# Experts of a top-capacity mixture: first layer of the next half expert before the second layer of the current one

### Which function is being tuned?

```python
x = L0_attn_x
xn = _layernorm(x, axis=-1)
x = x + _L0_attn_ref(xn, ...) + _L0_ffn_ref(xn, ...)

# _L0_ffn_ref: feat is xn as (8192, 256), E = 8, C = 1024, F = 1024
routed = feat[sort_by_expert].reshape(E, C, D)
h = layer_norm(routed, ln_g, ln_b)
h = jax.nn.gelu(jnp.einsum('ecd,edf->ecf', h, w1) + b1[:, None, :])
h = jnp.einsum('ecf,efd->ecd', h, w2) + b2[:, None, :]
out = routed + h        # then put back in the order of the tokens
```

### What was edited?

The second layer of unit n is preceded by the first layer of unit n + 1, on all engines. `hid` gets two sets, the gathered rows and the small statistics four buffers each (G = 4), and the gathers of unit n + 4 are issued behind the scatters of unit n. The turn of unit n + 2 stands behind chunk 1 of the second layer of unit n. The rounding and splitting of the next expert's first weights moves to the slot in which the current expert's first unit is in its second layer. At the start GpSimd issues the gathers of units 1 to 3 around the scales of units 0 and 1. Hunks that only replace `n % 2` by `n % G` are left out.

```diff
+    G = 4
...
         b1 = sb("b1", [P, E, NFC])
         b2 = [sb(f"b2_{i}", [P, D]) for i in range(2)]
         order = k["order_rows"]
-        g = [sb(f"g{u}", [P, CH, D]) for u in range(2)]
+        g = [sb(f"g{u}", [P, CH, D]) for u in range(G)]
         z = sb("z", [P, CH, D])
         nf = sb("nf", [P, KD, N])
         nT = [[sb(f"nT{u}{i}", [P, KD, N], F32R) for i in range(2)] for u in range(2)]
         act = [sb(f"act{i}", [P, N]) for i in range(UP)]
-        hid = [sb(f"hid{i}", [P, NFC, N], F32R) for i in range(2)]
+        hid = [[sb(f"hid{u}{i}", [P, NFC, N], F32R) for i in range(2)] for u in range(2)]
         y = [sb(f"y{u}", [P, CH, D]) for u in range(2)]
         st = sb("e_st", [P, CH, 6])
-        mv = [sb(f"e_mv{u}", [P, CH, 2]) for u in range(2)]
-        va = [sb(f"e_va{u}", [P, 2, CH]) for u in range(2)]
-        inv = [sb(f"e_inv{u}", [P, 2, CH]) for u in range(2)]
-        nm = [sb(f"e_nm{u}", [P, CH]) for u in range(2)]
-        zshift = [sb(f"e_zs{u}", [P, CH]) for u in range(2)]
-        xscale = [sb(f"e_xc{u}", [P, CH]) for u in range(2)]
-        xshift = [sb(f"e_xs{u}", [P, CH]) for u in range(2)]
+        mv = [sb(f"e_mv{u}", [P, CH, 2]) for u in range(G)]
+        va = [sb(f"e_va{u}", [P, 2, CH]) for u in range(G)]
+        inv = [sb(f"e_inv{u}", [P, 2, CH]) for u in range(G)]
+        nm = [sb(f"e_nm{u}", [P, CH]) for u in range(G)]
+        zshift = [sb(f"e_zs{u}", [P, CH]) for u in range(G)]
+        xscale = [sb(f"e_xc{u}", [P, CH]) for u in range(G)]
+        xshift = [sb(f"e_xs{u}", [P, CH]) for u in range(G)]
         one = sb("e_one", [P, CH])
         minus = sb("e_minus", [P, CH])
         up = [ctx.enter_context(nc.psum_tensor(f"up{i}", [P, N], F32)) for i in range(UP)]
...
             for ex in range(E):
                 load_b2(e, ex)
                 if ex + 1 < E:
+                    load_w1(e, ex + 1)
                     load_w2(e, ex + 1)
-                    load_w1(e, ex + 1)
             for u in range(2):
                 e.wait_ge(f_out[u], 16 * CH * E)
...
                 if n % U == 0 and fc % 2 == 0:
                     e.wait_ge(f_w2l, SPLITS * (n // U) + fc // 2 + 1)
             for i, (ph, pw) in enumerate(PRODUCTS):
-                ins = e.matmul(down[c % 2][:, 0:D], hid[ph][:, fc, c * P:(c + 1) * P], w2[pw][:, fc, :],
+                ins = e.matmul(down[c % 2][:, 0:D], hid[n % 2][ph][:, fc, c * P:(c + 1) * P], w2[pw][:, fc, :],
                                start=(fc == 0 and i == 0), stop=(fc == NFC - 1 and i == 2))
             if fc == NFC - 1:
                 ins.then_inc(f_dn, 1)
...
         def tensor_program(e):
             turn(e, 0, 0)
             turn(e, 0, 1)
+            for fc in range(NFC):
+                layer_up(e, 0, fc)
+                if fc == 5:
+                    turn(e, 1, 0)
+                    turn(e, 1, 1)
             for n in range(UNITS):
-                for fc in range(NFC):
-                    layer_up(e, n, fc)
-                for c in range(2):
-                    for fc in range(NFC - 1):
-                        layer_down(e, n, c, fc)
-                for c in range(2):
-                    layer_down(e, n, c, NFC - 1)
                 if n + 1 < UNITS:
-                    turn(e, n + 1, 0)
-                    turn(e, n + 1, 1)
-                for c in range(2, CH):
+                    for fc in range(NFC):
+                        layer_up(e, n + 1, fc)
+                for c in range(CH):
                     for fc in range(NFC):
                         layer_down(e, n, c, fc)
+                    if c == 1 and n + 2 < UNITS:
+                        turn(e, n + 2, 0)
+                        turn(e, n + 2, 1)
...
                          bias=b1[:, n // U, fc:fc + 1]).then_inc(f_act, 1)
             if fc % 2:
                 e.wait_ge(f_act, j + 1)
-                if n:
-                    e.wait_ge(f_dn, CH * n)
-                e.activation(hid[0][:, fc, :], act[fc % UP][:, :], ACT.Copy).then_inc(f_hh, 1)
+                if n >= 2:
+                    e.wait_ge(f_dn, CH * (n - 1))
+                e.activation(hid[n % 2][0][:, fc, :], act[fc % UP][:, :], ACT.Copy).then_inc(f_hh, 1)
         def scalar_program(e):
             for i in range(SPLITS):
...
             affine(e, 0, 0)
             affine(e, 0, 1)
             e.wait_ge(f_const, 16)
+            for fc in range(NFC):
+                gelu(e, 0, fc)
+                if fc == 2:
+                    scale_scalar(e, 1)
+                if fc == 5:
+                    affine(e, 1, 0)
+                    affine(e, 1, 1)
             for n in range(UNITS):
+                ex = n // U
                 for fc in range(NFC):
-                    gelu(e, n, fc)
+                    if n + 1 < UNITS:
+                        gelu(e, n + 1, fc)
                     if n % U == 0 and fc < SPLITS:
-                        round_w2(e, n // U, fc)
-                if n + 1 < UNITS:
-                    scale_scalar(e, n + 1)
-                if n % U and n + 1 < UNITS:
-                    for i in range(2):
-                        round_w1(e, n // U + 1, i)
-                if n + 1 < UNITS:
-                    affine(e, n + 1, 0)
-                    affine(e, n + 1, 1)
-                if n % U and n + 1 < UNITS:
-                    for i in range(2, 4):
-                        round_w1(e, n // U + 1, i)
+                        round_w2(e, ex, fc)
+                if n + 2 < UNITS:
+                    scale_scalar(e, n + 2)
+                    if n % U == 0:
+                        for i in range(SPLITS):
+                            round_w1(e, ex + 1, i)
+                    affine(e, n + 2, 0)
+                    affine(e, n + 2, 1)
...
         def moments(e, n, c):
             if c == 0:
-                e.wait_ge(f_g[n % 2], 16 * CH * (n // 2 + 1))
+                e.wait_ge(f_g[n % G], 16 * CH * (n // G + 1))
                 if n:
                     e.wait_ge(f_mv, n)
-            ins = e.bn_stats(st[:, c, :], g[n % 2][:, c, :])
+            ins = e.bn_stats(st[:, c, :], g[n % G][:, c, :])
             if c == CH - 1:
                 ins.then_inc(f_bn, 1)
         def aggregate(e, n):
             e.wait_ge(f_bn, n + 1)
-            if n >= 2:
-                e.wait_ge(f_std, 7 * (n - 1))
+            if n >= G:
+                e.wait_ge(f_std, 7 * (n - G + 1))
             for c in range(CH):
-                ins = e.bn_aggr(mv[n % 2][:, c, :], st[:, c, :])
+                ins = e.bn_aggr(mv[n % G][:, c, :], st[:, c, :])
             ins.then_inc(f_mv, 1)
         def scale_vector(e, n):
-            u = n % 2
+            u = n % G
             e.wait_ge(f_std, 7 * n + 4)
             if n:
                 e.wait_ge(f_turn, 2 * n)
...
                 e.wait_ge(f_hh, j // 2 + 1)
             else:
                 e.wait_ge(f_act, j + 1)
-                if n:
-                    e.wait_ge(f_dn, CH * n)
-                e.tensor_copy(hid[0][:, fc, :], act[fc % UP][:, :]).then_inc(f_hv, 1)
+                if n >= 2:
+                    e.wait_ge(f_dn, CH * (n - 1))
+                e.tensor_copy(hid[n % 2][0][:, fc, :], act[fc % UP][:, :]).then_inc(f_hv, 1)
                 e.wait_ge(f_hv, j // 2 + 1)
-            e.tensor_tensor(hid[1][:, fc, :], act[fc % UP][:, :], hid[0][:, fc, :].bitcast(F32), ALU.subtract).then_inc(f_hl, 1)
+            e.tensor_tensor(hid[n % 2][1][:, fc, :], act[fc % UP][:, :], hid[n % 2][0][:, fc, :].bitcast(F32),
+                            ALU.subtract).then_inc(f_hl, 1)
         def finish(e, n, c):
             u = n % 2
...
             e.wait_ge(f_base, CH * n + c + 1)
             if n >= 2:
                 e.wait_ge(f_out[u], 16 * CH * (n // 2))
-            e.scalar_tensor_tensor(y[u][:, c, :], down[c % 2][:, 0:D], xshift[u][:, c:c + 1], g[u][:, c, :],
+            e.scalar_tensor_tensor(y[u][:, c, :], down[c % 2][:, 0:D], xshift[n % G][:, c:c + 1], g[n % G][:, c, :],
                                    ALU.add, ALU.add).then_inc(f_y, 1)
         def vector_program(e):
...
             scale_vector(e, 0)
             split_n(e, 0, 0)
             split_n(e, 0, 1)
+            for c in range(CH):
+                moments(e, 1, c)
+            aggregate(e, 1)
             add_x(e, 0)
+            for fc in range(NFC):
+                split_hid(e, 0, fc)
+                if fc == 2:
+                    scale_vector(e, 1)
+                if fc == 5:
+                    split_n(e, 1, 0)
+                    split_n(e, 1, 1)
+            add_x(e, 1)
             for n in range(UNITS):
+                ex = n // U
                 for fc in range(NFC):
-                    split_hid(e, n, fc)
+                    if n + 1 < UNITS:
+                        split_hid(e, n + 1, fc)
                     if n % U == 0 and fc < SPLITS:
-                        split_w2(e, n // U, fc)
-                    if n + 1 < UNITS and 2 <= fc < CH + 2:
```

(82 more changed lines are left out.)

### What did one profiled run look like?

The page is one execution under the profiler, slowest core; times in us unless marked ns, Lnnn a source line. Parts: engine busy times, 40 slices in busy tenths (PEclk is TensorE's granted clock), DMA queues, the critical chain, the costliest instruction groups (busy, mean ns, idle before and its releaser), DMA issues. The chain is left out here.

```text
span 1168.4 us, 21144 instructions
## 1 busy us (share of the span) xinstructions
PE 1060.9 (91%) x7286; PEld 694.5 (59%) x7286; DVE 834.0 (71%) x1940; ACT 746.9 (64%) x966; POOL 724.7 (62%) x760
## 2 busy tenths in 40 slices
PE   3599999899999999999999998299999999999997
PEld 2445554444454445444444445188888888888887
DVE  6799896587778777778776795266675766667673
ACT  1187888678787878888888874155444445544542
POOL 3678878576766677676758521445556666556662
PEclk9799999999999999999999999599999999999999
DMA  3578678568575947786677740332432424244222
GB/s 116 121 174 177 182 163 164 109 136 153 154 144 112 188 120 156 126 176 132 147 144 164 144 91 19 133 104 45 114 90 60 122 46 122 46 113 110 42 44 28
DMA packets 84043, 138.18 MB, mean 118 GB/s; under 512 B 12496, under 2 KB 38352, under 8 KB 81872
## 3 DMA queue, kind: packets, MB, share of 16 engines
q1 hardware_dynamic: 55632, 103.84, 39.0%
q0 software_dynamic: 12288, 16.79, 8.8%
q10 hardware_dynamic: 16000, 15.99, 5.2%
HBM read 86.25 MB, written 50.33 MB: 117 GB/s over the span
## 5 line engine op out<-in xcount | busy, mean ns | idle before, releaser
L571 ACT ACTIVATE prob<-S 128x1024 f32<-128x1024 f32 x512 | 498.4, 1022 | 113.6 <-PE S L401 112.7
L416 PE MATMUL pv<-prob,v 128*17 128x512 f32 x2048 | 244.8, 595 | 1.8 <-DVE oT L715 1.7
L401 PE MATMUL S<-stq,stk 64*128 64x512 f32 x1024 | 197.6, 453 | 13.3 <-ACT prob L571 9.5
L1225 PE MATMUL dn<-w,hid 128*128 128x256 f32 x1536 | 193.9, 284 | 7.7 <-DVE hid L1391 7.4
L1225 PEld LDWEIGHTS dn<-w,hid 128*128 128x128 f32 x1536 | 188.0, 191 | 11.8 <-DVE hid L1391 10.1
L1213 PE MATMUL up<-nT,w 128*128 128x512 f32 x768 | 182.2, 397 | 13.2 <-DVE w L1327 10.8
L1213 PEld LDWEIGHTS up<-nT,w 128*128 128x128 f32 x768 | 146.1, 192 | 45.3 <-DVE w L1327 12.2
L1291 ACT ACTIVATE act<-up,b 128x512 f32<-128x512 f32 x128 | 87.9, 687 | 126.9 <-PE up L1213 125.3
L401 PEld LDWEIGHTS S<-stq,stk 64*128 64x128 f32 x1024 | 83.0, 184 | 135.7 <-ACT prob L571 107.4
L1452 POOL DMA_INDIRECT out<-y,order_rows x64 | 107.4, 1678 | 46.9 <-DVE y L1399 33.5
L1006 POOL TENSOR_TENSOR sq<-raw 128x512 f32<-128x512 f32 x64 | 66.5, 1040 | 92.3 <-DVE raw L682 61.9
(11 more groups left out here) (175 smaller groups left out, 1887.0 us busy)
## 6 DMA issues: line engine op xcount, KB each, us to landing
stk<-parts SPq DMA_DIRECT2D x192, 128.0 KB, 4.3
stq<-parts SPq DMA_DIRECT2D x192, 128.0 KB, 6.5
parts<-hi SPq DMA_DIRECT2D x64, 256.0 KB, 2.1
parts<-lo SPq DMA_DIRECT2D x64, 256.0 KB, 2.0
out<-ao ACTq DMA_DIRECT2D x32, 256.0 KB, 4.6
w1raw<-in_w SPq DMA_DIRECT2D x8, 1024.0 KB, 6.9
w2raw<-in_w SPq DMA_DIRECT2D x8, 1024.0 KB
xb<-in_x ACTq DMA_DIRECT2D x13, 512.0 KB, 4.6
```

The source lines that it names most:

```text
L401: ins = e.matmul(S[n % 2][:, h, :], stack["k"][u][64 * h:64 * h + 64, p, c * P:(c + 1) * P], stack["q"][u][64 * h:64 * h + 64, p, :], star ...
L416: ins = e.matmul(pv[32 * j:32 * j + VW, :], v[b % 2][:, c, 8 * u + 4 * g + j, :], prob[(2 * t + j // 2) % RING][:, j % 2, :], start=(c == ...
L571: e.activation(prob[n % RING][:, :, :], S[n % 2][:, :, :], ACT.Exp).then_inc(s_exp, 1)
L1225: ins = e.matmul(down[c % 2][:, 0:D], hid[ph][:, fc, c * P:(c + 1) * P], w2[pw][:, fc, :], start=(fc == 0 and i == 0), stop=(fc == NFC - 1 ...
```

### How long did it take before?

| what | before |
|---|---|
| median of 3 runs | 1173.84 us |
| the profiled execution's own time | 1170.18 us |
| its span in the profile | 1168.4 us |
| TensorE matmul (PE) busy | 1060.9 us (91%) |
| VectorE (DVE) busy | 834.0 us (71%) |
| ScalarE (ACT) busy | 746.9 us (64%) |
| GpSimd (POOL) busy | 724.7 us (62%) |
| PE busy from 776 to 1112 us (six stretches of 56 us) | 53.12, 52.63, 53.63, 52.35, 52.33, 52.95 us |
| PE busy from 1112 to 1168 us | 48.40 us |
| first matmul of the first unit's first layer | 756.39 us |

### Faster or slower?

The kernel now needs 2.4% less time.

| | before | after |
|---|---|---|
| median, same chip and runs | 1175.24 us | 1146.35 us (1144.45 to 1148.67) |
| the profiled execution's own time | 1170.18 us | 1145.61 us |
| its span | 1168.4 us | 1143.8 us |
| first matmul of the first layer to last matmul ("the stage") | 756.39 to 1162.51 = 406.1 us | 759.97 to 1136.91 = 376.9 us |
| recorded waits of TensorE inside the stage | 21.1 us | 1.1 us |

The ratio is 0.976, with a 95% interval from 0.9725 to 0.9795: 28.9 us less by the medians. The forecast was 1155 us, 1149 to 1163, so the fall was larger than the range allowed. In the profiled pair the stage became 29.2 us shorter. It also began 3.6 us later, for a reason that lies ahead of the experts' code (from the first gather to the first moments it is 8.6 us before and 8.7 us after), and the tail was 1.0 us longer; hence 24.6 us between the two spans.

A forecast was written before the change was run, and what follows sets the result against it. The prediction took TensorE to bound the kernel from 756 us on, with only its idle time removable. 1173.8 us less 20.8 us of steady waits plus 2 us for the second turn gave 1155 us, between 1149 and 1163.

The forecast's parts named there:

- TensorE bounds the stage: From 756 us on the kernel is bound by TensorE, which hardly stands idle between its matmuls.
- its idle time is all that can go: The change removes no matmul, so only TensorE's waits can go; their steady part in the experts' stage is 20.8 us.
- Its 11.7 us a unit for the second layer: Twelve units between 800 and 1100 us keep TensorE busy for 140.8 us in the second layer, 11.7 us a unit.
- a wait is worth its recorded idle time: The steady TensorE waits of 10.8, 7.4 and 2.6 us were taken off the time at their recorded size.
- The sum: 1173.8 us before, less 20.8 us of steady TensorE waits, plus 2 us for the second turn, gives 1155 us.
- the hid wait goes: TensorE's 7.4 us wait for the last hid pieces goes, with 11.3 us of first-layer matmuls between hid and its use.
- the w wait goes by the earlier split: TensorE's 10.8 us wait for the next expert's first weights should go, split while 5.9 us of second-layer chunks remain.
- the z wait: TensorE's steady 2.6 us wait for z should go; the 20.4 us wait at the start stays.
- GpSimd isn't the bound: GpSimd's scatters and gathers take 11.4 us a unit, with the scales below a unit's 24 us.
- the start gains nothing: The first moments wait for a landed gather, not the queue behind it, so fewer gathers ahead bring nothing.
- the second turn costs about 2 us: Inside the first unit's first layer, the second turn waits for its own gather and scales; about 2 us allowed.
- The rival: In-order DVE or GpSimd queue holds TensorE 1.5 us more in each of 16 units, about 1198 us; slower case 0.05.

### Why the prediction missed its range

The forecast was 1155 us, between 1149 and 1163 us. The kernel took 1146.35 us, 28.9 us less than before, where 18.8 us less were expected.

**The main cause of the gain: the buffers and the place of the weight split, much less the order of the layers.** In the old order, four gather buffers alone brought 16.0 of the 28.9 us (1158.95 against 1174.93 us), and with the earlier rounding and splitting of the next expert's first weights 25.3 us (1149.63 us). The interleaving of the layers, the largest part of the edit, added about 3.3 us to that; with the weight split in its old place the two orders differ by 1.6 us (1158.95 and 1157.32 us). Without the fourth buffer the changed kernel was only 6.1 us faster than before (1168.84 us), and with the weight split put back it lost 11.0 us.

**That TensorE bounds the stage and that its idle time is all that can go: right.** From the first first-layer matmul to the last matmul, TensorE's recorded waits fell from 21.1 to 1.1 us, and the prediction had them nearly gone. Its 11.7 us a unit for the second layer divided by twelve units what were 1111 matmuls, 11.6 units; over all 16 units it is 12.1 us (193.9 us). No term of the sum hangs on that.

**That a wait is worth its recorded idle time: wrong, and this step moved the number out of the range.** The sum priced the waits at 20.8 us. The stage from the first first-layer matmul to the last matmul shrank by 29.2 us for 20.0 us of recorded waits, 1.5 us for each. The missing 9.2 us are of two kinds.

- Each stop also costs what the trace books as busy. With one added stop of TensorE in each of 16 units it was 0.2 us a stop beside the recorded wait. Before had some 35 stops (14 for z, 13 for hid, 7 for w, 1 for y), which by that is about 7 us. TensorE's busy time in the stage indeed fell from 385.0 to 375.9 us, with the loss of the next point in it. The Trainium skill, "Perfetto Trace Analysis", section "Tensor Engine Instruction (MATMUL, LD_WEIGHTS)", says that the end of a TensorE instruction is estimated from its size and a delay of the SBUF, so that its time is "a model, not a measurement". The busy time that fell with no matmul removed agrees with that.
- After some of the longer stops the granted clock fell from 2.4 to 1.2 GHz. Before had one such place, behind waits of 1.17, 0.20 and 1.81 us, where the granted clock was 0.57 for 3.6 us and a first layer took 12.80 us instead of the 11.2 us behind the six other waits for w. That is 1.6 us; after had no such place. (Both kernels begin the stage at the lower level, behind the wait of 20 us for the first z, at 0.58 before and 0.56 after. That cancels.) With the added stops it followed six of seven stops of 2.35 us or more and none of nine stops of 0.58 or 0.71 us, and cost 8.8 us.

**That the hid wait goes because 11.3 us of first-layer matmuls now stand between hid and its use: true, but not the cause of the wait.** It was there because of the moments, which waited in DVE's queue (20.4 us in 13 waits) for a gather that could only be issued once a buffer was free. Four buffers removed the wait in the old order. In the changed order with three buffers DVE still waited 29.0 us for gathers and no hid wait showed, so the matmuls do cover it; but the same late gather came back as z waits of 18.5 us.

**That the w wait goes by the earlier split and the z wait because the moments no longer hang on a late gather: right for w, in part for z.** With four buffers alone the w wait stayed at 9.8 of 10.8 us, and it went when the split was moved too. The z wait stayed at 1.5 of 2.6 us in both of these kernels, and only with the new order did it fall to 0.3 us.

**That GpSimd isn't the bound, since its work of a unit is below 24 us: right for the changed kernel, misleading for before.** With two buffers its work was part of a loop: finish, four scatters and gathers, landing, moments, hid, next finish. When the weight waits were taken away with two buffers only, the hid waits grew from 7.4 to 15.7 us and the kernel gained just 5.6 us; with four buffers the same edit brought 9.3 us and no hid wait. The Trainium skill, "Perfetto Trace Analysis", section "Optimization Strategy", says that a gap that repeats on the engine that should be saturated can mean too few buffers. Here that was so, and the row to read it from was DVE's wait for the gathered rows, not a wait of TensorE.

**That the start gains nothing and the second turn costs about 2 us: nearly right.** From the first gather to the first moments it took 8.6 us before and 8.7 us after; the turn inside the first unit's first layer made no wait, and the next unit's first layer waited 0.8 us. The allowance of 2 us was 1 us too much.

**The rival, that an in-order queue holds TensorE 1.5 us longer in each unit, about 1198 us: not met in the changed kernel**, but close by. With three gather buffers TensorE waited 18.5 us for z, 1.2 us a unit.

The sum was 20.8 - 2 = 18.8 us, and the stage fell by 29.2 us. Of the 10.4 us between them 9.2 come from waits priced too low and the rest from the allowance. The median of before itself came out 1.4 us higher with its fourth run (1175.24 after 1173.84 us).

### What carries over to other kernels?

Follow a short wait of the bounding engine one step further, to what delayed the engine that released it; here a DMA wait of DVE stood behind the hid wait, and more gather buffers did most of what looked like the work of a new schedule. When several waits lie on a loop through a buffer, removing one can mostly feed the next, so free the buffer first. Price each stop of TensorE at more than its recorded idle time: in this case the stage fell by 1.5 us for each recorded microsecond, and each stop cost at least 0.2 us beside its row.

### What did the runs show of the hardware?

The loss of the granted clock was not the same for equal stops. With a stop added to each unit, five of six stops of 2.35 us were followed by the 1.2 GHz level for some 1.5 us of lost time, and the sixth was not; the nine of 0.58 or 0.71 us never were. With three gather buffers it followed three of six waits for z of 2.06 to 2.36 us and none of the shorter ones. A row of short stops can do it too: with two gather buffers and the weight split moved, it twice followed hid waits of 0.18, 0.31 and 1.17 us close together and cost 1.5 us each time, while six single waits of 1.12 to 1.17 us in that kernel were not followed by it. What decides between equal stops was not tried.

The first first-layer matmul lay between 756.4 and 764.0 us in the eight profiled executions, although the attention part ahead of it is the same code in all of them. So stages are compared more sharply than spans between single traces.
